# Features of two later batches placed between the tiles of both hops in a one-core graph-network kernel

**Profiler page.** The page is one execution under the profiler, slowest core; times in us unless marked ns, Lnnn a source line. Parts: engine busy times, 40 slices in busy tenths (PEclk is TensorE's granted clock), DMA queues, the critical chain, the costliest instruction groups (busy, mean ns, idle before and its releaser), DMA issues.

```text
span 369.3 us, 6838 instructions
## 1 busy us (share of the span) xinstructions
PE 342.3 (93%) x2396; PEld 317.9 (86%) x2396; DVE 276.4 (75%) x731; ACT 220.5 (60%) x483; POOL 246.1 (67%) x265
## 2 busy tenths in 40 slices
PE   8269799999999999999999999999999999999990
PEld 6157789898989999898989999898989999898980
DVE  0566669788787969688787969688787969586782
ACT  1328663657677565657677565657677565647531
POOL 2304877686968677786968687786968686746621
PEclk9669999999999999999999999999999999999996
DMA  7999892766839494856848494856744364030222
GB/s 179 191 207 195 125 173 57 131 118 126 142 103 128 115 170 116 142 108 132 132 106 130 110 171 115 145 103 141 126 115 71 104 115 115 2 96 19 57 56 60
DMA packets 87506, 43.84 MB, mean 119 GB/s; under 512 B 37261, under 2 KB 87184, under 8 KB 87472
## 3 DMA queue, kind: packets, MB, share of 16 engines
q1 hardware_dynamic: 86688, 42.48, 60.9%
q10 hardware_dynamic: 704, 0.79, 0.9%
q0 software_dynamic: 80, 0.13, 0.2%
HBM read 35.00 MB, written 8.39 MB: 117 GB/s over the span
## 4 chain that ended last, share of the span: by engine, by line
DVE 56%; ACT 26%; issue 7%; SPq 4%; POOL 2%; PE 2%; DMA 1%; DVEq 0%; POOLq 0%; ACTq 0%
DVE alpha L582 9%; DVE y L618 8%; DVE at L557 7%; DVE h L608 7%; DVE g L595 6%; DVE stats L625 6%; DVE xw L568 6%; ACT alpha_high L458 5%; ACT expo L454 5%; ACT g_high L440 5%; ACT xw L441 5%; ACT expo L448 3%; ACT g_high L464 3%; DVE g_low L574 2%; DVE inv_sum L593 2%
## 5 line engine op out<-in xcount | busy, mean ns | idle before, releaser
L774 POOL TENSOR_TENSOR alpha_low<-alpha,alpha_high 128x512 fp32r<-128x512 f32 x64 | 84.3, 1338 | 19.4 <-ACT alpha_high L458 19.4
L319 PE MATMUL feat_ps<-w_high,xt_high 128*128 128x258 f32 (+1 forms) x256 | 88.7, 346 | 7.3 <-DVE w_low L713 7.3
L321 PE MATMUL feat_ps<-w_high,xt_low 128*128 128x258 f32 (+1 forms) x256 | 88.4, 345 | 0.0
L320 PE MATMUL feat_ps<-w_low,xt_high 128*128 128x258 f32 (+1 forms) x256 | 88.2, 344 | 0.0
L448 ACT ACTIVATE expo<-si_ps,xw 128x512 f32<-128x512 f32 x64 | 43.5, 682 | 62.5 <-PE si_ps L339 62.5
L354 PE MATMUL hop_ps<-g_high,alpha_high 128*128 128x258 f32 x256 | 74.4, 291 | 2.7 <-POOL alpha_low L774 2.7
L356 PE MATMUL hop_ps<-g_high,alpha_low 128*128 128x258 f32 x256 | 72.4, 283 | 0.0
L355 PE MATMUL hop_ps<-g_low,alpha_high 128*128 128x256 f32 x256 | 72.0, 281 | 0.0
L574 DVE TENSOR_TENSOR g_low<-feat_ps,g_high 128x256 fp32r<-128x256 f32 x64 | 27.2, 425 | 56.8 <-ACT xw L441 56.8
L458 ACT CAST alpha_high<-alpha 128x512 fp32r<-128x512 f32 x64 | 40.4, 634 | 46.0 <-DVE alpha L582 44.9
L369 PE MATMUL hop_ps<-g_high,alpha_high 128*128 128x256 f32 x240 | 67.4, 281 | 0.2 <-DVE h L608 0.2
(11 more groups left out here) (69 smaller groups left out, 666.1 us busy)
## 6 DMA issues: line engine op xcount, KB each, us to landing
a_blk<-in_adj_dram SPq DMA_DIRECT2D x64, 256.0 KB, 5.3
x_blk<-in_x_dram SPq DMA_DIRECT2D x64, 128.0 KB, 4.5
x_res<-in_x_dram SPq DMA_DIRECT2D x64, 128.0 KB, 2.7
out_dram<-y SPq DMA_DIRECT2D x60, 128.0 KB, 2.3
w_raw<-in_L_gnn_Wk_dram SPq DMA_DIRECT2D x2, 256.0 KB, 9.2
wv_sb<-in_L_gnn_Wv_dram ACTq DMA_DIRECT2D x1, 256.0 KB, 3.9
aw_row<-in_L_gnn_aw_dram ACTq DMA_DIRECT2D x1, 256.0 KB, 5.8
w_raw<-in_L_gnn_Wk_dram ACTq DMA_DIRECT2D x1, 256.0 KB, 7.3
```

Of the source, the lines that this page charges most:

```text
L319: pe.matmul(ps, xh, w_high[:, dt, c0:c1], start=(dt == 0), stop=False)
L320: pe.matmul(ps, xh, w_low[:, dt, c0:c1], start=False, stop=False)
L321: mm = pe.matmul(ps, xl, w_high[:, dt, c0:c1], start=False, stop=(dt == DT - 1))
L774: pool.tensor_tensor(alpha_low[:, n.slot, j, :], alpha[:, j, :], alpha_high[:, n.slot, j, :].bitcast(F32), ALU.subtract).then_inc(alpha_sp ...
```

**Starting point.**

- median of 3 runs: 374.21 us (373.87 to 375.07)
- profiled execution: time, span: 371.39 us, 369.3 us
- busy share of the span: PE, DVE, ACT, POOL: 93%, 75%, 60%, 67%
- PE busy in 0 to 45 us: 30.22 us
- PE busy in 45 to 345 us: 298.02 us
- PE busy in 150 to 235 us; DVE, ACT, POOL there: 84.35 us; 68.15, 56.11, 63.58 us
- PE busy from 345 us to the end: 14.05 us
- granted clock, 0 to 20, 20 to 45, 45 to 345 us: 0.78, 0.90, 1.00
- DVE begins to turn the first x; both halves take: at 11.24 us; 1.30 us
- the last h leaves PSUM (DVE): at 359.63 us
- the last two tiles are normalised (DVE): 362.38 to 363.11 us

**Task.**

```python
Xw = X @ Wv + bv
sj = Xw @ aw[:d, 0]
si = Xw @ aw[d:, 0]
e = jax.nn.leaky_relu(sj[:, None, :] + si[:, :, None] + ab[0], negative_slope=0.2)
alpha_matrix = A * jnp.exp(e)
transition = alpha_matrix / (jnp.sum(alpha_matrix, axis=-1, keepdims=True) + 1e-12)
H = jnp.zeros(X.shape[:-1] + (d,), dtype=X.dtype)
Xk = X
for k in range(Wk.shape[0]):                 # Wk.shape[0] is 3
    H = H + Xk @ Wk[k] + bk[k]
    Xk = jnp.einsum('bij,bjd->bid', transition, Xk)
...
x = _layernorm(x + jax.nn.relu(H), axis=-1)
```

**Modification.** PE now alternates hop1 of batch b with features_b of b+2; two tiles of features_a of b+1 and the spread of b+2 follow, and the other two tiles of features_a stand between the first tiles of hop2. The split x and xw0 have three slots for this. The head begins with features_a, whose weights are now issued first on ACT's queue, and then makes features_b. In the first iteration hop1 goes source by source over three tiles. The attention is multiplied in place in `expo`, and POOL now makes tiles 0 and 1 of it. The last two output tiles are stored in one piece per quarter, on SP's and ACT's queues.

```diff
...
     POOL_ALPHAS = NT // 2
+    AHEAD = 3
...
-        xt_high = sb("xt_high", [P, 2, DT, N], F32R)
-        xt_low = sb("xt_low", [P, 2, DT, N], F32R)
+        xt_high = sb("xt_high", [P, AHEAD, DT, N], F32R)
+        xt_low = sb("xt_low", [P, AHEAD, DT, N], F32R)
         at = sb("at", [P, NT, N])
-        xw0 = sb("xw0", [P, 2, NT, WB])
+        xw0 = sb("xw0", [P, AHEAD, NT, WB])
...
             load_x(batch(0))
-            for c, k in enumerate((2, 1)):
-                sp.dma_start(w_raw[:, :, c * D:(c + 1) * D], wk_d[k]).then_inc(wa_loaded, 16)
+            load_x(batch(1))
             load_a(batch(0))
-            load_x(batch(1))
+            sp.wait_ge(xt_turned, DT)
+            load_x(batch(2))
             load_res(batch(0))
             load_a(batch(1))
-            load_res(batch(1))
-            sp.wait_ge(xt_turned, DT)
-            load_x(batch(2))
+            sp.wait_ge(xt_turned, DT * 2)
+            load_x(batch(3))
             sp.wait_ge(adj_turned, NT)
             load_a(batch(2))
-            for b in range(2):
-                sp.wait_ge(xt_turned, DT * (b + 2))
-                load_x(batch(b + 3))
+            load_res(batch(1))
+            sp.wait_ge(xt_turned, DT * 3)
+            load_x(batch(4))
             for b in range(B):
                 if b + 3 < B:
                     next_a(batch(b))
+                if b:
+                    store(batch(b - 1))
                 if b + 5 < B:
                     next_x(batch(b))
-                if b:
-                    store(batch(b - 1))
                 if b + 2 < B:
                     next_res(batch(b))
             sp.wait_ge(normalised, NT * LAST.at + EARLY)
             for q in range(NQ):
                 sp.dma_start(out_d[LAST.at, q][:, :EARLY],
                              y[q * Q:(q + 1) * Q, LAST.slot, :EARLY]).then_inc(stored[LAST.slot], 16)
-            for t in range(EARLY, NT):
-                sp.wait_ge(last_normalised, t - EARLY + 1)
-                for q in range(NQ):
-                    sp.dma_start(out_d[LAST.at, q][:, t],
-                                 y[q * Q:(q + 1) * Q, LAST.slot, t]).then_inc(stored[LAST.slot], 16)
+            sp.wait_ge(last_normalised, NT - EARLY)
+            for q in range(NQ // 2):
+                sp.dma_start(out_d[LAST.at, q][:, EARLY:],
+                             y[q * Q:(q + 1) * Q, LAST.slot, EARLY:]).then_inc(stored[LAST.slot], 16)
             sp.wait_ge(stored[0], 16 * NQ * (B // 2))
-            sp.wait_ge(stored[1], 16 * NQ * (B // 2 + NT - EARLY))
+            sp.wait_ge(stored[1], 16 * NQ * (B // 2 + 1))
...
-                if n.at:
-                    pe.wait_ge(feat_out, g2_left(before_of(n), t))
+            def features_b(n, t, a=None, b=None):
...
+                if a:
+                    pe.wait_ge(g2_split, g2_count(a, t))
+                if b:
+                    pe.wait_ge(xw0_kept, xw0_count(b, t))
                 split_product(feat_ps[:, t, 0:WB], WA, WA + WB, n, t).then_inc(featB_done, 1)
...
             def spread_si(n):
-                pe.wait_ge(feat_out, xw0_left(n, NT - 1))
+                pe.wait_ge(xw0_kept, xw0_count(n, NT - 1))
                 after(pe, leaky_done, NT * n.at)
                 for t in range(NT):
                     mm = pe.transpose(si_ps[:, t * P:(t + 1) * P],
-                                      xw0[:, n.slot, t, SI:SI + 1].to_broadcast([P, P]), ident[:, :])
+                                      xw0[:, slot3(n), t, SI:SI + 1].to_broadcast([P, P]), ident[:, :])
                 mm.then_inc(si_spread, 1)
...
                 for _ in range(products):
                     pe.matmul(hop_ps[:, 1, :], warm[:, 0:P], warm[:, :], start=True, stop=True)
+            def first_iteration(b, n, m):
+                for j in range(NT):
+                    for t in range(HOP_BANKS):
+                        hop1(b, t, (j,))
+                    if j == 1:
+                        spread_si(n)
+                hop1(b, NT - 1)
+                for t in range(NT):
+                    features_a(n, t, b=n)
+                for t in range(NT):
+                    hop2(b, t)
+                    features_b(m, t, a=n)
+                spread_si(m)
+
             def iteration(b, n=None, m=None):
-                hop1(b, 0)
+                last_a = b if n and not m else None
+                for t in range(NT):
+                    hop1(b, t)
+                    if m:
+                        if b == SECOND:
+                            features_b(m, t, b=n)
+                        else:
+                            features_b(m, t, a=b)
                 if n:
-                    spread_si(n)
-                hop1(b, 1)
-                hop1(b, 2)
-                hop1(b, 3)
-                if n:
-                    for t in range(NT):
-                        features_a(n, t)
+                    features_a(n, 0, a=last_a, b=m)
+                    features_a(n, 1, a=last_a, b=m)
+                if m:
+                    spread_si(m)
                 if b == LAST:
                     for sources in (range(NT // 2), range(NT // 2, NT)):
                         hop2(b, 0, sources)
                         hop2(b, 1, sources)
-                for t in range(2 if b == LAST else 0, NT):
-                    hop2(b, t)
-                    if m:
-                        features_b(m, t)
+                else:
+                    hop2(b, 0)
+                    features_a(n, 2, a=last_a, b=m)
+                    hop2(b, 1)
+                    features_a(n, 3, a=last_a, b=m)
+                hop2(b, 2)
+                hop2(b, 3)
             warm_up(WARM_UPS)
             sum_bias()
+            pe.wait_ge(wa_split, DT)
+            for t in range(NT):
+                features_a(FIRST, t)
             pe.wait_ge(w0_split, 1)
             pe.wait_ge(folded_split, 1)
             for t in range(NT):
-                features_b(FIRST, t)
+                features_b(FIRST, t, a=FIRST)
+            features_b(SECOND, 0, b=FIRST)
             pe.wait_ge(ident_made, 1)
-            pe.wait_ge(wa_split, 1)
             spread_si(FIRST)
-            for t in range(NT):
-                features_a(FIRST, t)
-            for t in range(NT):
-                features_b(SECOND, t)
+            for t in range(1, NT):
+                features_b(SECOND, t, b=FIRST)
             pe.wait_ge(ones_made, 1)
-            for b in range(B):
+            first_iteration(FIRST, SECOND, THIRD)
+            for b in range(1, B):
                 iteration(batch(b), next_to(b, 1), next_to(b, 2))
...
-                alphas_made(act, n, j)
-                act.copy(alpha_high[:, n.slot, j, :], alpha[:, j, :]).then_inc(alpha_high_made, 1)
+                act.wait_ge(alpha_made[j], n.at + 1)
+                act.copy(alpha_high[:, n.slot, j, :], expo[:, j, :]).then_inc(alpha_high_made, 1)
...
                                    bias=shift[:, b.slot, t:t + 1],
                                    scale=inv_std[:, b.slot, t:t + 1]).then_inc(normalised, 1)
+            def score(n, j):
+                leaky(n, j)
+                exponential(n, j)
+
             def iteration(b, n=None, x=None, last=None):
                 if n:
-                    leaky(n, 0)
-                    exponential(n, 0)
+                    score(n, 0)
+                    leaky(n, 1)
                 high_g1(b, 0)
                 if n:
-                    leaky(n, 1)
                     exponential(n, 1)
+                    score(n, 2)
                 high_g1(b, 1)
...
-                    leaky(n, 2)
+                    score(n, 3)
+                    high_alpha(n, 0)
                 high_g1(b, 2)
                 if n:
-                    exponential(n, 2)
-                    leaky(n, 3)
+                    high_alpha(n, 1)
+                if last and b != LAST:
+                    normalise(last, range(EARLY))
                 high_g1(b, 3)
+                if last and b != LAST:
+                    normalise(last, range(EARLY, NT))
+                if last and b == LAST:
+                    normalise(last)
                 if n:
-                    exponential(n, 3)
-                    for t in range(NT):
-                        high_g2(n, t)
-                        high_alpha(n, t)
-                if last:
-                    normalise(last)
+                    high_g2(n, 0)
+                    high_alpha(n, 2)
+                    high_g2(n, 1)
                 if x:
                     high_x(x, 0)
+                if n:
+                    high_alpha(n, 3)
+                    high_g2(n, 2)
+                if x:
                     high_x(x, 1)
-
-
+                if n:
+                    high_g2(n, 3)
+
...
+            for c, k in enumerate((2, 1)):
+                act.dma_start(w_raw[:, :, c * D:(c + 1) * D], wk_d[k]).then_inc(wa_loaded, 16)
             act.dma_start(wv_sb[:, :, :], wv_d).then_inc(wv_loaded, 16)
...
```

(215 more changed lines are left out.)

95 lines of the change are left out of this document (35 added, 60 removed).

**Effect.** Run time went up by 5.6%.

The kernel after takes 395.24 us (median of four runs, 393.94 to 397.14), the kernel before in the same comparison 374.07 us: a ratio of 1.0562 with a 95% interval of 1.0525 to 1.0600. It is 21 us slower.

A forecast was written before the change was run, and what follows sets the result against it. PE was taken as the limit from 45 to 345 us, so only gaps could go. From 374.2 us, 8 (head), 2 (loop) and 2.5 (tail) were subtracted, giving 361.7, stated as 362 us; range 355 to 369 us.

The forecast's parts named there:

- The loop: Some 14 iterations: 4 us gained by issuing the spread later, less 2 us for new stalls, so 2 us gained.
- the gap at the spread: In the loop, the spread stands 0.44 us behind the preceding matmul instead of 0.12; issued later, 0.3 us saved per iteration.
- the allowance of 2 us for stalls: In the loop, 2 us taken back from the gain, since fewer columns now cover the split of g1.
- The way to a slower time that the forecast named: Hop2 stalls 1 us on g1's low part in 15 iterations, costing 15 us, about 377 us; slower had chance 0.06.
- The head: Before features_a of the second batch: PE starts earlier and the chain shortens, 37 us instead of 45.47, 8 us gained.
- The tail: Last stores: eight on one queue issue for 3.81 us; two on each of two queues about 1 us, 2.5 us gained.

**Why the prediction was wrong.**

The forecast was 362 us with a chance of 0.91 for faster; the kernel takes 395.24 us. The main cause is the order of DVE's and ACT's programs in the loop. At the end of 12 of the 14 iterations the first matmul of hop1 waits 1.4 to 2.0 us for the low part of g2, tile 3 (21.8 us in all). Between the first hop2 tile and that low part DVE has 8.43 us of rows and waits, and PE only 7.0 us of work. With ACT and DVE reordered, and PE and POOL as in the change, that wait is gone and the kernel took 361.49 us.

- **The loop, forecast as 2 us gained** (4 us from the gap at the spread, less 2 us for new stalls): it lost 27.4 us over 14 iterations. The first half of the step held: the gap at the spread is gone, and in the reordered version the period fell from 20.71 to 20.37 us, 0.34 us per iteration where 0.3 was forecast. The step that failed is the allowance of 2 us for stalls. It was reasoned from the columns that PE has between hop1 and hop2, and from there the forecast looked at the split of g1 alone. It did not follow the order in which DVE and ACT now do their work. The loss adds up as follows: 22.9 us of recorded waits (with the one on g1), 6 us at half clock, and, less the gain, 14 times 0.34 us at the spread, make 24 us. Each of the 13 stalls costs some 0.28 us more than is recorded as wait (an iteration with a full stall takes 22.65 us against 20.37 without, and 2.0 of the 2.28 us are the wait); that is about the rest.
- **Where the 8.43 us come from.** Two waits for ACT, 1.24 and 1.23 us: DVE makes a part of alpha, or turns a half of x, and ACT splits that before the g2 tile that DVE needs next. Two rows of y that take 0.90 and 1.48 us instead of 0.43, beside instructions of POOL. No single one of them is the cause; what counts is the sum against PE's 7.0 us. Taking the last g2 parts ahead of the half of x alone gave 376.84 us, with 0.2 us left in front of hop1 and a new wait of features_b for the late x; cutting POOL's low part of x to 4 of 512 columns made the row of 1.48 us one of 0.43 and gave 378.98 us and a stall of 0.96 us. In the reordered kernel the stretch is 5.23 us, with both rows of y still long (1.57 and 1.47 us).
- **Why it was not in the kernel before.** Its DVE program made all four low parts of g2 ahead of the first hop2 tile. The stretch that the change builds, with hop2 tiles taken out between them, did not exist.
- **That the last features_a tile comes late is not the fault.** With all of features_a put ahead of hop2 and nothing else changed, the kernel took 449.1 us: PE then had 4.2 us of work behind the first hop2 tile instead of 7.0, and the stall grew from 2.0 to 4.2 us.
- **The way to a slower time that the forecast named**, a wait of hop2 on the low part of g1 in each iteration (377 us), was the wrong wait. From the second batch on it occurs once, 1.1 us, in the iteration ahead of the last, where no features_b spreads hop1 out.
- **The clock took a further part.** In 4 of 14 iterations PE worked some 4 us at half clock behind a wait, 1.5 us longer each time, of which the shorter stall at the end of that iteration gave 0.55 us back. The forecast priced the stalls without it.
- **The head, forecast as 8 us gained.** Its end, the start of features_a of the second batch, came at 39.73 us, where 37 had been forecast: the first spread came at 25.73 us (24.5 forecast), and features_a 14.0 us behind it (12.5 forecast). Against the trace of before (45.47 us) that is a gain of 5.7 us, against a second trace of the same head, from the kernel before with other last stores (49.04 us), 9.3 us, so this part of the step was about right. By the first hop1 of the second batch 1.4 us were left (4.9 us against the second trace), because the spread at the end of the first iteration waits 3.9 us for DVE's xw0. The forecast did not look behind the first mark. What this wait cost the kernel after was not tested by itself: in the reordered kernel it is 1.4 us, and there a run with the spread moved took 361.75 us, the same as without.
- **The tail, forecast as 2.5 us**: right. The last stores alone, put into the kernel before, gave 371.99 us, 2.2 us less.

With DVE and ACT reordered the change is worth 12.7 us (374.15 to 361.49 us), and the forecast had been 12.5. That the two agree so closely is in part luck, for the terms do not: against the two traces of the old head, with its loop and its tail, the reordered kernel gained 2.5 or 6.1 us in the head (8 forecast), 3.3 us in the loop (2 forecast) and 3.4 us in the tail (2.5 forecast). The error of the forecast lay in taking idle time for room: it held DVE's 68 busy us of 85 against PE's full ones and concluded that only gaps could go. DVE's average load left room; the order of its and ACT's instructions did not.

**What to carry to other kernels.**

When work is placed anew on the engine that sets the time, walk the programs of the engines that serve it, instruction by instruction, from the first result that they receive to the last operand that they must return, and compare that stretch with the work that the main engine has left behind that result. An operand that returns late because its engine first does something for a later step, or sends something to a third engine that is queued ahead, costs in each iteration. Put such work where the serving engine idles anyway: here 34 us of 395 went with a new order on two engines.

**What the hardware showed beyond the expectation.**

- DVE's y reads two operands from SBUF. Beside POOL it took up to 1.49 us in the kernel after instead of 0.43. One of these started at 191.71 us, 0.1 us behind POOL's low part of x (191.61 to 192.91), and ended 0.3 us behind that. With that POOL instruction cut to 4 columns it took 0.43 us. The Trainium skill (SBUF — State Buffer, section Who interferes with whom) says that a DVE instruction with two SBUF inputs contends with a GpSimd instruction that reads SBUF, and that the order of issue decides which of the two is blocked; the trace agrees, with POOL's instruction 0.1 us ahead and y ending 0.3 us behind it.
- PE's clock fell to its lower level behind three of the eight stalls of 2.0 us (a fourth fall followed a wait of 3.9 us), and over the next 3.9 us the granted clock was 0.56 to 0.62. Behind the other five stalls of 2.0 us, and behind the four of 1.4 to 1.5 us, it stayed at 1.00. With a stall of 4.2 us in nearly every iteration the granted clock was 0.88 on average in the loop; without stalls it was 1.00.
